# Feed-forward layer: two of its four activation tiles in 16-bit halves, signs as weights, second scale applied after the sum

## What was changed

The weights of the contract become bare signs, in 32 bits for all four tiles and in 16 bits for tiles 0 and 1; alpha is kept as a tile of its own. Gelu of tile 0 still goes to a 32-bit tile in SBUF, that of tile 1 goes back into its PSUM bank. ScalarE copies both to 16-bit high halves; GpSimd makes the low half of tile 0 and VectorE that of tile 1. The contract takes tiles 2 and 3 in 32 bits and tiles 0 and 1 as two 16-bit products each. VectorE multiplies the sum by alpha into SBUF, and GpSimd adds it to x (VectorE for the last block). The two passes share one object with running counters, and the moments of the second attention's first sequence move from the first to the second step of the pass.

```diff
-        s2_flat = wf["w2"][:].rearrange("p a c -> p (a c)")
+        s2_flat = wf["sign2"][:].rearrange("p a c -> p (a c)")
+        half_flat = wf["sign2_half"][:].rearrange("p a c -> p (a c)")
...
+        dve.scalar_tensor_tensor(out=half_flat, in0=w2_flat[:, 0:2 * DIM], scalar=0.0, in1=self.below[:, 1, 0:2 * DIM],
+                                 op0=ALU.is_gt, op1=ALU.subtract)
...
-        dve.tensor_tensor(wf["w2"][:], self.alpha_bank[:, 0:DIM].unsqueeze(1).to_broadcast([P, HT, DIM]), wf["w2"][:], ALU.mult).then_inc(self.alpha_taken, 1)
+        dve.tensor_copy(wf["alpha2"][:], self.alpha_bank[:, 0:DIM]).then_inc(self.alpha_taken, 1)
...
-        self.hidden = s.sb("hidden", [P, 2, HT, BLOCK], F32)
+        self.hidden = s.sb("hidden", [P, 2, HT - 1, BLOCK], F32)
+        self.hid_hi = s.sb("hid_hi", [P, 2, 2, BLOCK], F16)
+        self.hid_lo = s.sb("hid_lo", [P, 2, 2, BLOCK], F16)
+        self.out = s.sb("out", [P, 2, TPB, DIM], F32)
...
-            if n > 0:
+            if n > 0 and j == 1:
+                pe.wait_ge(self.second_lo, n)
+            elif n > 0:
                 pe.wait_ge(self.gelu_ready, HT * n - HT + j + 1)
...
     def pe_contract(self, pe, n):
         pe.wait_ge(self.gelu_ready, HT * n + HT)
-        at_least(pe, self.summed, n)
+        pe.wait_ge(self.first_lo, n + 1)
+        pe.wait_ge(self.second_lo, n + 1)
+        at_least(pe, self.scaled, n)
         for t in range(TPB):
             tok = slice(t * P, (t + 1) * P)
-            for j in range(HT):
-                mm = pe.matmul(self.down[:, t, :], self.hidden[:, n % 2, j, tok], self.w["w2"][:, j, :],
-                               start=(j == 0), stop=(j == HT - 1))
+            for j in (2, 3):
+                pe.matmul(self.down[:, t, :], self.hidden[:, n % 2, j - 1, tok], self.w["sign2"][:, j, :],
+                          start=(j == 2), stop=False)
+            for j in (0, 1):
+                sign = self.w["sign2_half"][:, j, :]
+                pe.matmul(self.down[:, t, :], self.hid_hi[:, n % 2, j, tok], sign, start=False, stop=False)
+                mm = pe.matmul(self.down[:, t, :], self.hid_lo[:, n % 2, j, tok], sign, start=False, stop=(j == 1))
         mm.then_inc(self.down_ready, 1)
 
...
+    def act_gelu_tile(self, act, n, j, to):
+        act.wait_ge(self.up_ready, HT * n + j + 1)
+        act.activation(to, self.up[:, j, :], ACT.Gelu, bias=self.w["b1"][:, j:j + 1],
+                       scale=self.w["alpha1"][:, j:j + 1]).then_inc(self.gelu_ready, 1)
+
     def act_gelu(self, act, n):
         at_least(act, self.down_ready, n - 1)
-        for j in range(HT):
-            act.wait_ge(self.up_ready, HT * n + j + 1)
-            act.activation(self.hidden[:, n % 2, j, :], self.up[:, j, :], ACT.Gelu, bias=self.w["b1"][:, j:j + 1],
-                           scale=self.w["alpha1"][:, j:j + 1]).then_inc(self.gelu_ready, 1)
+        par = n % 2
+        self.act_gelu_tile(act, n, 0, self.hidden[:, par, 0, :])
+        self.act_gelu_tile(act, n, 1, self.up[:, 1, :])
+        act.wait_ge(self.gelu_ready, HT * n + 1)
+        act.activation(self.hid_hi[:, par, 0, :], self.hidden[:, par, 0, :], ACT.Copy).then_inc(self.hid_hi_ready, 1)
+        act.wait_ge(self.gelu_ready, HT * n + 2)
+        act.activation(self.hid_hi[:, par, 1, :], self.up[:, 1, :], ACT.Copy).then_inc(self.hid_hi_ready, 1)
+        self.act_gelu_tile(act, n, 2, self.hidden[:, par, 1, :])
+        self.act_gelu_tile(act, n, 3, self.hidden[:, par, 2, :])
 
...
+    def pool_lo(self, pool, n):
+        par = n % 2
+        pool.wait_ge(self.hid_hi_ready, 2 * n + 1)
+        at_least(pool, self.down_ready, n - 1)
+        pool.tensor_tensor(self.hid_lo[:, par, 0, :], self.hidden[:, par, 0, :], self.hid_hi[:, par, 0, :],
+                           ALU.subtract).then_inc(self.first_lo, 1)
+
+    def pool_sum(self, pool, n):
+        x4 = self.x_block(n)
+        pool.wait_ge(self.scaled, n + 1)
+        pool.wait_ge(self.bias_added, n + 1)
+        pool.tensor_tensor(x4, x4, self.out[:, n % 2, :, :], ALU.add).then_inc(self.summed, 1)
+
+    def pool_ahead(self, pool, base):
         for n in range(4):
-            self.pool_rstd(pool, n)
+            self.pool_rstd(pool, base + n)
             if n < 3:
-                self.pool_bias(pool, n)
+                self.pool_bias(pool, base + n)
+        self.pool_lo(pool, base)
 
     def pool_step(self, pool, n):
-        if n + 3 < BLOCKS:
+        if n % BLOCKS > 0:
+            self.pool_sum(pool, n - 1)
+        if self.there(n, 1):
+            self.pool_lo(pool, n + 1)
+        if self.there(n, 3):
             self.pool_bias(pool, n + 3)
-        if n + 4 < BLOCKS:
+        if self.there(n, 4):
             self.pool_rstd(pool, n + 4)
+        if n + 1 == BLOCKS:
+            self.pool_sum(pool, n)
 
...
-    def dve_sum(self, dve, n):
+    def dve_hidden_lo(self, dve, n):
+        par = n % 2
+        dve.wait_ge(self.hid_hi_ready, 2 * n + 2)
+        at_least(dve, self.down_ready, n - 1)
+        dve.tensor_tensor(self.hid_lo[:, par, 1, :], self.up[:, 1, :], self.hid_hi[:, par, 1, :],
+                          ALU.subtract).then_inc(self.second_lo, 1)
+
+    def dve_scale(self, dve, n):
+        dve.wait_ge(self.down_ready, n + 1)
+        at_least(dve, self.summed, n - 1)
+        dve.tensor_tensor(self.out[:, n % 2, :, :], self.down,
+                          self.w["alpha2"][:].unsqueeze(1).to_broadcast([P, TPB, DIM]), ALU.mult).then_inc(self.scaled, 1)
+
+    def dve_last_sum(self, dve):
+        n = 2 * BLOCKS - 1
         x4 = self.x_block(n)
+        dve.wait_ge(self.scaled, n + 1)
         dve.wait_ge(self.bias_added, n + 1)
-        dve.wait_ge(self.down_ready, n + 1)
-        dve.tensor_tensor(x4, x4, self.down, ALU.add).then_inc(self.summed, 1)
+        dve.wait_ge(self.summed, n)
+        dve.tensor_tensor(x4, x4, self.out[:, n % 2, :, :], ALU.add).then_inc(self.summed, 1)
 
     def dve_step(self, dve, n, x_ready=None):
-        if n + 2 < BLOCKS:
+        if n % BLOCKS > 0:
+            self.dve_scale(dve, n - 1)
+        if self.there(n, 1):
+            self.dve_hidden_lo(dve, n + 1)
+        if self.there(n, 2):
             self.dve_lo(dve, n + 2)
-        if n + 3 < BLOCKS:
+        if self.there(n, 3):
             self.dve_apply(dve, n + 3)
-        if n + 4 < BLOCKS:
+        if self.there(n, 4):
             if x_ready is not None:
-                dve.wait_ge(x_ready, n + 5)
+                dve.wait_ge(x_ready, n % BLOCKS + 5)
             self.dve_moments(dve, n + 4)
-        self.dve_sum(dve, n)
+        if not self.there(n, 1):
+            self.dve_scale(dve, n)
 
 
...
-                        dve.wait_ge(f1.summed, 1)
-                        moments(0)
                         dve.memset(one_rows[:], 1.0).then_inc(tables_set, 1)
                         dve.tensor_copy(unit[:], ident[:]).then_inc(tables_set, 1)
                         dve.memset(mean_col[:], 1.0 / (WSCALE * CHUNK)).then_inc(tables_set, 1)
                         dve.memset(v_scale[:], 1.0 / WSCALE).then_inc(columns_set, 1)
                     if n == 1:
+                        dve.wait_ge(ff.summed, 1)
+                        moments(0)
...
-                    f2.dve_step(dve, n, out_added)
+                    ff.dve_step(dve, BLOCKS + n, out_added)
+                ff.dve_last_sum(dve)
```

More of the change, by code:

```diff
@@ L1010, with __init__ @@
 class FeedForward:
-    def __init__(self, nc, ctx, x_all, ident, minus_half, w, tag, banks):
-        s = Space(nc, ctx, tag)
+    def __init__(self, nc, ctx, x_all, ident, minus_half, w, banks):
+        s = Space(nc, ctx, "f")
         self.x_all, self.w = x_all, w
@@ L1023, in __init__ @@
         self.gelu_ready = s.sem("gelu_ready")
+        self.hid_hi_ready = s.sem("hid_hi_ready")
+        self.first_lo = s.sem("first_lo_ready")
+        self.second_lo = s.sem("second_lo_ready")
         self.down_ready = s.sem("down_ready")
+        self.scaled = s.sem("scaled")
         self.bias_added = s.sem("bias_added")
@@ L1029, in x_block, with there @@
     def x_block(self, n):
+        n = n % BLOCKS
         return self.x_all[:, n * TPB:(n + 1) * TPB, :]
+    def there(self, n, by):
+        return n % BLOCKS + by < BLOCKS
     def sp_store(self, sp, out):
         for n in range(BLOCKS):
-            sp.wait_ge(self.summed, n + 1)
+            sp.wait_ge(self.summed, BLOCKS + n + 1)
             sp.dma_start(out[:, n * TPB:(n + 1) * TPB, :], self.x_block(n)).then_inc(self.stored, 16)
@@ L1052, in pe_contract @@
         pe.wait_ge(self.gelu_ready, HT * n + HT)
-        at_least(pe, self.summed, n)
+        pe.wait_ge(self.first_lo, n + 1)
+        pe.wait_ge(self.second_lo, n + 1)
+        at_least(pe, self.scaled, n)
         for t in range(TPB):
             tok = slice(t * P, (t + 1) * P)
-            for j in range(HT):
-                mm = pe.matmul(self.down[:, t, :], self.hidden[:, n % 2, j, tok], self.w["w2"][:, j, :],
```

(112 more changed lines are left out.)

## What the kernel has to compute

```python
def _binarize(w):
    alpha = mean(abs(w), axis=1, keepdims=True)
    return alpha * sign(w)

def _L0_ffn_ref(x, w1, b1, w2, b2):      # w1 512 x 128, w2 128 x 512
    h = einsum('bsd,hd->bsh', x, _binarize(w1)) + b1
    h = gelu(h, approximate=False)
    return einsum('bsh,dh->bsd', h, _binarize(w2)) + b2

x = x + attention_a(layernorm(x))
x = x + _L0_ffn_ref(layernorm(x))
x = x + attention_b(layernorm(x))
x = x + _L0_ffn_ref(layernorm(x))
```

## The kernel as it stood

| | value |
|---|---|
| time, median of 3 runs | 1227.36 us |
| profiled execution, its own time | 1229.17 us |
| span of the profiled execution | 1227.3 us |
| TensorE matmul busy | 1090.6 us, 89% |
| VectorE busy | 1031.5 us, 84% |
| ScalarE busy | 938.5 us, 76% |
| GpSimd busy | 790.2 us, 64% |
| stretch 905 to 958 us (first pass): TensorE / VectorE / ScalarE / GpSimd busy | 46.39 / 36.84 / 29.08 / 18.90 us |
| stretch 1180 to 1227 us (second pass): the same | 41.23 / 23.05 / 20.59 / 11.42 us |

### One profiled run, no edit

The page is one execution under the profiler, slowest core; times in us unless marked ns, Lnnn a source line. Parts: engine busy times, 40 slices in busy tenths (PEclk is TensorE's granted clock), DMA queues, the critical chain, the costliest instruction groups (busy, mean ns, idle before and its releaser), DMA issues. The chain is left out here.

```text
span 1227.3 us, 47205 instructions
## 1 busy us (share of the span) xinstructions
PE 1090.6 (89%) x19882; PEld 816.8 (67%) x19882; DVE 1031.5 (84%) x1686; ACT 938.5 (76%) x1283; POOL 790.2 (64%) x691
## 2 busy tenths in 40 slices
PE   1379999999999999999999999999868789889788
PEld 0256777777777777777777777777746566666567
DVE  5589999999999999999999999999677578787663
ACT  2569989989899898989989899899535466666453
POOL 3759888888888888898888888888143111111131
PEclk9999999999999999999999999999989899999989
DMA  6011112112121111211112121121000011111001
GB/s 232 17 36 42 49 37 50 41 41 50 37 52 40 44 48 39 51 39 47 44 39 52 37 50 42 41 50 37 2 1 16 24 42 29 29 42 39 3 18 52
DMA packets 38425, 51.59 MB, mean 42 GB/s; under 512 B 12166, under 2 KB 19366, under 8 KB 37960
## 3 DMA queue, kind: packets, MB, share of 16 engines
q1 hardware_dynamic: 35240, 44.64, 13.9%
q10 hardware_dynamic: 2976, 3.94, 1.0%
HBM read 6.58 MB, written 2.10 MB: 7 GB/s over the span
## 5 line engine op out<-in xcount | busy, mean ns | idle before, releaser
L928 DVE TENSOR_TENSOR ah_pt_lo<-ah_turned,ah_pt_hi 128x1024 f16<-128x1024 f32 x256 | 312.2, 1219 | 37.6 <-ACT ah_pt_hi L746 37.3
L921 DVE TENSOR_REDUCE ah_neg_max<-ah_scores 128x2 bf16<-128x1024 f32 x256 | 310.8, 1214 | 0.0
L739 ACT ACTIVATE ah_turned<-ah_turned 128x1024 f32<-128x1024 f32 x256 | 261.2, 1020 | 26.2 <-PE ah_turned L618 26.2
L746 ACT ACTIVATE ah_pt_hi<-ah_turned 128x1024 f16<-128x1024 f32 x256 | 262.0, 1023 | 8.1
L660 PE MATMUL ah_pv<-ah_v_hi,ah_pt_hi 128*128 128x65 f16 x2048 | 213.9, 195 | 1.2 <-DVE ah_heads_out L936 1.0
L661 PE MATMUL ah_pv<-ah_v_lo,ah_pt_hi 128*128 128x64 f16 x2048 | 212.0, 192 | 0.0
L662 PE MATMUL ah_pv<-ah_v_hi,ah_pt_lo 128*128 128x65 f16 x2048 | 210.8, 193 | 0.0
L660 PEld LDWEIGHTS ah_pv<-ah_v_hi,ah_pt_hi 128*128 128x128 f16 x2048 | 184.6, 97 | 21.7 <-issue 1.3
L529 POOL TENSOR_TENSOR ah_sin_part<-ah_sin_part,aw_sin 128x512 f32<-128x512 f32 x126 | 159.9, 1269 | 57.3 <-DMA ah_sin_part<-ah_qk_full 56.6
L661 PEld LDWEIGHTS ah_pv<-ah_v_lo,ah_pt_hi 128*128 128x128 f16 x2048 | 187.5, 98 | 0.7
L662 PEld LDWEIGHTS ah_pv<-ah_v_hi,ah_pt_lo 128*128 128x128 f16 x2048 | 187.6, 97 | 0.0
(11 more groups left out here) (245 smaller groups left out, 2526.2 us busy)
## 6 DMA issues: line engine op xcount, KB each, us to landing
ah_sin_part<-ah_qk_full SPq DMA_DIRECT2D x512, 64.0 KB, 2.1
b_k_stack<-b_k_hi SPq DMA_DIRECT2D x64, 32.0 KB, 2.0
out_x<-m_x_all SPq DMA_DIRECT2D x8, 256.0 KB, 2.0
m_x_all<-in_x ACTq DMA_DIRECT2D x1, 1792.0 KB, 8.7
b_q_stack<-b_q_hi ACTq DMA_DIRECT2D x56, 32.0 KB, 1.9
p_w_raw<-in_w_a SPq DMA_DIRECT2D x1, 1344.0 KB, 11.1
b_k_stack<-b_k_lo SPq DMA_DIRECT2D x32, 32.0 KB, 2.1
b_q_stack<-b_q_lo SPq DMA_DIRECT2D x32, 32.0 KB, 2.0
```

The lines of the kernel that those rows point to most:

```text
L739: act.activation(turned[:, u % 2, :, :, :], turned[:, u % 2, :, :, :], ACT.Exp).then_inc(exp_ready, 1)
L746: act.activation(pt_hi[:, u, :, :, :], turned[:, u % 2, :, :, :], ACT.Copy).then_inc(pt_hi_ready, 1)
L921: dve.tensor_reduce(neg_max[:, u, :], scores[:], AX.X, ALU.max, negate=True).then_inc(max_ready, 1)
L928: dve.tensor_tensor(pt_lo[:, u, :, :, :], turned[:, u % 2, :, :, :], pt_hi[:, u, :, :, :], ALU.subtract).then_inc(pt_split, 1)
```

## Measured

Slower: a run takes 1.6% more time than it did.

The changed kernel took 1248.14 us (median of 4 runs, 1247.23 to 1248.58) against 1226.82 us of the kernel before in the same session. The ratio is 1.0165, with a 95% interval of 1.0151 to 1.0179: slower by 1.65%, about 20 us.

What follows compares the result with a forecast made beforehand. Two loops, ScalarE's and one over two blocks, set the order; a block stays at 6.2 us. Starts plus 2.2 us each, ends minus 1.5 and about 0.8, first pass up to 1 more: plus 1 to 3, 1229 us, range 1222 to 1234.

Steps and rivals of the forecast that it cites:

- the side to which 0.26 was given: Whole kernel: slower than before by over 0.3%, chance 0.26.
- the term for the first pass: First pass, second attention's pieces between blocks: VectorE and GpSimd have less room, 1 us or less more.
- The contract's saving: Contract of each block: half its 32-bit entries plus sixteen 16-bit products take 2.7 us, not 3.8 us, 1.1 us less.
- The terms at the ends: Both passes: plus 2.2 us each at the start; at the end minus 1.5 us in the second, about minus 0.8 in the first.
- the longer ScalarE and the shorter TensorE cancel in a block's loop: Loop over two blocks: 1.1 us more ScalarE and 1.1 us less TensorE cancel, staying at 6.2 us a block.
- The rival that I had named: Blocks follow TensorE's own work: 14 win half a microsecond or more, about 1220 us; faster by over 0.3% had 0.20.
- The start of the second pass: Start of either pass: two blocks of Gelus come before the loop, plus 2.2 us each.
- The end of the pass: End of second pass: last two contracts win 2.2 us, the split sum costs 0.7 us, minus 1.5 us.
- the split sum costs little: End of a pass: scaling and adding as two instructions costs 0.7 us.

## Looking back

### Why the prediction was wrong

I forecast 1229 us in a range of 1222 to 1234 us, with 0.54 for a time within 0.3% of before; the kernel took 1248.14 us. The time came out on the side to which 0.26 was given, and far outside the range.

**The main cause.** The change moved VectorE's work on block n's sum from the end of step n to the start of step n+1. In the first pass over the blocks, pieces of the second attention stand between two steps, and they now stand ahead of the product with alpha that frees the only accumulator bank. The contracts there waited 16.0 us for it (1.9 us before for the sum). With the product alone put back at the end of its own step the kernel took 1238.2 us instead of 1248.1 us. With the halves taken out and the product left late it took 1243.8 us, and with both undone 1229.2 us. So the late place costs 13.6 us by itself and 9.9 us beside the halves, while the halves (two copies on ScalarE and two subtractions a block) cost 8.4 us beside an early product and 4.7 us beside the late one. The late place is the larger of the two causes.

**The step that failed** is the term for the first pass, "1 us or less more there". I had worked the order of a block out in the second pass, where no pieces stand between the blocks and where the late place cost nothing, and carried it over to the first pass with a small supplement. By the traces this pass with what follows it, up to the second attention's first exponential, took 15.8 us more. The changed order was in the diff, and the lengths of the pieces were in the trace of before: a fill of 3.47 us, a fill of 1.76 us, and pieces that wait for TensorE. Put between a contract's end and the product, they give the three longest waits, of 3.4 to 6.2 us. In the longest, 2.25 us belong to the second attention's moments, which the change put one step later; they read x after the first sum, which comes a step later too. That move was not tested by itself: with the product early and the moments late, and no halves, the kernel took 1229.2 us.

**The lower clock was missed.** The forecast had no term for it. After a wait of 6.2 us the contract ran at a granted clock of 0.50 (1.2 GHz) and took 5.6 us where one at the full clock took 2.9 us. With matmuls that nothing reads put into the three longest waits the clock stayed at 1.00, the contracts took 2.9 us, and the kernel took 1244.7 us: of the 20 us about 3 (1 to 6 with both intervals) are the clock's in these three contracts. The Trainium skill says in "TensorE: Matmul & The Clock Gate", Part 1, section "What's actually happening", that the array's clock has a half-rate and a full-rate state and that idling brings it to the half rate; the contracts behind these waits agree.

**The contract's saving was nearly right.** I forecast 2.7 us instead of 3.8 us, and a contract at the full clock took 2.9 us. The 2.7 us was a slip of the sum: half of 3.8 us and sixteen products at 0.06 us are 2.86 us. The terms at the ends also add up to plus 2.1 to plus 3.1 us, not to plus 1 to plus 3 us as I wrote. Neither slip matters beside 20 us.

**That the longer ScalarE and the shorter TensorE cancel in a block's loop was nearly right.** I forecast 6.2 us a block for the second pass in both kernels. The high halves of x of its last five blocks came 6.25 us apart before and 6.39 us apart after, those of the last three 6.15 and 6.50 us: 0.6 us in all over four blocks. The rival that I had named, that the blocks follow TensorE's own work and win half a microsecond each from the shorter contract, did not come about: the loop as a whole did not become shorter. One term I left out is GpSimd: VectorE's norm takes 1.54 us instead of 1.10 us where it runs beside GpSimd's new subtraction. With these subtractions left out for all but two blocks, on a kernel with the early product, the norm was back at its old length and the time fell from 1238.7 to 1233.4 us. A block there took 6.29 us by either count, so part of the small difference remains. The Trainium skill describes the blocking in "SBUF — State Buffer", section "Who interferes with whom": VectorE in a two-port mode and GpSimd share a pair of ports, and the later one to issue is blocked until the first is done. The trace of the changed kernel agrees by its times: the norm at 1219.67 us is held while the subtraction from 1219.20 to 1220.35 us runs. In which mode the norm ran, it does not show.

**The start of the second pass was under-sized.** I forecast plus 2.2 us for the start of each pass, for two blocks of Gelus. In the first pass this held: the high half of block 2 came 2.0 us later behind that of block 1 than before. In the second pass it came 4.8 us later, and that of block 3 another 1.9 us. There the high half of block 2 came 10.1 us after the first Gelu instead of 5.3 us, because VectorE makes the first low half only behind its other work and TensorE waited 4.0 us for it. Making this half earlier took 2.4 us out of that wait and nothing measurable out of the time (1238.7 us against 1238.2 us), so the start does not get its time back by this half alone. The end of the pass went nearly as forecast, 2.1 us less where I had 1.5 us. The second pass as a whole lost 4.5 us.

**That the split sum costs little was right, but it was under-sized.** I gave the second instruction at the end 0.7 us; scale and sum in two instructions, without halves and without the late place, cost 2.0 us (interval 0.9 to 3.2 us).

**What stays open:** of the 8.4 us that the halves cost beside an early product, about 5 us (3 to 8 with both intervals) went with GpSimd's subtractions, by a way that is only partly seen. The other 3 us were not divided between ScalarE's two copies and VectorE's subtraction.

### What to carry to other kernels

When a change moves an instruction across a step's border, list for every stage what else stands between its old and its new place on that in-order engine; a place that is free in one stage can hold microseconds of fills and waits in another. Work out the waiting of the one-buffer resource from there (here an accumulator bank freed late), not from the busy share. Then price the half clock too: behind waits of 3.4 to 6.2 us TensorE's contracts took 4.5 to 5.6 us instead of 2.9 us here. An elementwise piece given to an engine with idle time is not free either: beside GpSimd's subtraction VectorE's norm took 1.54 us instead of 1.10 us.

### What the runs showed of the hardware

A fill on GpSimd of 3.5 us held some instructions of VectorE, even tiny ones. In the kernel with the product put back at the end of its own step, GpSimd's fill ran from 915.63 to 919.14 us, and a cast of 128x128 on VectorE that otherwise takes 0.16 us was under way as long (start us, length us):

```profile
915.63 3.51 POOL L1819 MEMSET b_k_stack<- 128x4096 f16 x1
915.63 3.59 DVE L1995 CAST b_unit<-m_ident 128x128 bf16<-128x128 f32 x1
915.96 3.26 DVE L1171 TENSOR_TENSOR f_hid_lo<-fb_banks,f_hid_hi 128x512 f16<-128x512 f32 x1
```

The subtraction behind it, otherwise 0.69 us, starts within the cast and ends with it, so it was most likely held by its place in the queue: in the changed kernel a subtraction of the same form (the low half of x, at 916.47 us) took 0.69 us under the same fill, which ran there from 914.66 to 918.16 us. The norm there, at 917.08 us, took 3.54 us instead of 1.11 us, beside the fill and the additions and subtractions of GpSimd behind it. In the kernel before, the fill from 914.21 to 917.72 us met two instructions on 128x4 elements of the attention's moments, a tensor_scalar and the one queued 0.08 us behind it. They took 2.70 and 2.62 us instead of 0.17 us and both ended at 917.74 us. Three tensor_tensor on 128x4 elements at 914.69 to 914.85 us, under the same fill, took 0.16 to 0.17 us. So not every instruction of VectorE is held.
